# First attention of a two-layer gated cross-attention kernel: softmax sums turned by token, fewer reciprocals, and an identity product that brings them back

## Chip, cores and metric

One core of one Trainium2 chip runs the whole program in one launch. The metric is the device time in microseconds: 355.56 us, the median of three runs (354.35 to 356.33).

## What is computed

Eight sequences (b = 0 to 7) of 128 tokens by 256 features go through two layers, each an attention over a context of the same shape and a feed-forward, each with a tanh gate and a residual. This case is about the first attention. It treats features as positions: q and k are 128 channels by 256 positions, in 16 heads of 8 channels, so a head's scores are 256 x 256:

```python
dot = jnp.einsum('bhdt,bhds->bhts', q, k) / math.sqrt(HEAD_DIM)
dot = mask * dot - (1.0 - mask) * NEG
amap = jax.nn.softmax(dot, axis=-1) * mask
out = jnp.einsum('bhts,bhds->bhdt', amap, v)
x = x + jnp.tanh(g_xattn[0]) * out
```

After it come a feed-forward with quantised activations and ternary weights, a second causal attention, and a mixture of eight experts. The next layer normalisation of a block needs the whole block of x.

## The kernel before, in words

Each engine has its own instruction list, written out by hand; semaphores order them. The first attention is a software pipeline: a loop index i runs from 0 to LAST = 11 (on POOL and DVE a little further), with eight places u (0 to 7) inside on PE and ACT, and sixteen places k (two per u) on DVE. In turn i the engines work on different blocks:

- PE projects q and k of block i (L1110, L1118), computes scores for the row maxima of block i-2 (`score_for_max`, L1153, L1156), scores less the maximum of a pair of heads 30 places behind (`score_less_max`, L1184, L1188), and products with the values 32 places behind (`weigh_values`, L1206, L1217). At u = 2 it turns the maxima of block i-3 (L1161), at u = 3 it projects v of block i-3 (L1133, L1140), at u = Z_PLACE = 5 it calls `swap_sums(i - 5)` (L1221, L1234).
- DVE reduces each bank of scores to row maxima (`row_max`, L803, L810), and after k = 15 splits them into two bf16 parts (`split_maxima`, L813, L817 and L819). After row maximum k = RECIP_AT = 12 it calls `recip_sums(i - 5)` (L822, L826). In turn 11 the swap is at u = 0 and the reciprocal at k = 1; for block 7 they follow in turn 12 and behind `up(0)`. At k = 2 come the statistics of the finished x of block i-6 (L828). Turns 10 and 11 have no row maxima; `quantise_x` (L850) has fixed places there (QUANTISE_X, L255), and PE's turns of the quantised blocks too (TURN_X).
- SP stores the turned maxima to DRAM and loads them back into the rows of the stacked q (L333, L341); PE waits for that at u = 6, before the first scores less the maximum of a block.
- ACT does the exponentials (`exps`, L578, L585), and between them evicts q (L563), k, v (L599), the maxima, and at the end of turn b + 4 the bank with block b's weighted values and sums (`evac_oz`, L602, L607) into `ozs`. After turns 6 and 7 it sums the magnitudes of w1 and w2 (L556).
- POOL per turn: `split` of q and k (L402, to turn 7), the rstd of a block (L398, L399), `spread_v` (L412, L419 and L428), `attn_out` (L431), and in turns 8 and 9 the rounding of w1 and w2 (L448, L451).

Bank 7 of PSUM is shared: q and k projections, turned maxima, v, the swapped sums and later the turned x. `ozs` has two halves of 256 columns (t). In each, every slot of 8 rows holds either a head's weighted values or, in the neighbouring slot, its sum repeated over 8 rows; which of the two it is alternates with the half. `swap_sums` multiplies both halves with a permutation that exchanges neighbouring slots, so that every row of values finds its sum in PSUM, 128 x 256. DVE takes the reciprocal of all 128 x 256, and POOL in `attn_out` gates the two halves (L436, L437), adds them (L439), multiplies by the reciprocal (L441) and adds to x (L443).

After the loop, the feed-forward stage has its own loops: PE `up` (L1276), `turn_h`, `down`; DVE `hidden` (L925, L934), `hidden_scales`; POOL `round_hidden`.

Of the kernel before, what the change touches and what calls it, by code (L numbers as in the profile page):

```python
# [6 lines left out]
def gated_cross_attention_blocks(nc, x_in, ctx_in, mask_rows, mask_cols, g_xattn, g_ffn,  # L7
# [59 lines left out]
    swap = np.zeros((P, 2, P), np.float32)  # L67
    for c in range(P):
        swap[c ^ D0, (c // D0) % 2, c] = 1.0
    c_swap = nc.inline_tensor(swap, "c_swap").ap()  # L70
# [8 lines left out]
    with stack:  # L79
# [3 lines left out]
        def sem(name):  # L83
# [64 lines left out]
        swap_z = sb("swap_z", [P, 2, P])  # L148
# [7 lines left out]
        recip_z = sb("recip_z", [P, F])  # L156
# [55 lines left out]
            s_ps s_max m_parts m_ps m_rows m_stored m_stacked t_ps prob_ready o_ps o_read o_gated z_ps z_recip o_scaled v_evac x0_ready mv1_ready rstd1  # L212
# [28 lines left out]
        K_PLACE, MAXIMA_PLACE, V_PLACE, Z_PLACE = 1, 2, 3, 5  # L241
        RECIP_AT = 12
# [25 lines left out]
        def _(sp):  # L268
# [11 lines left out]
            def store_free_rows(z):  # L280

                for w in range(2):
# [10 lines left out]
                 (swap_z[:, :, :], c_swap), (slot_of[:, :], c_slot))  # L293
# [92 lines left out]
        def _(pool):  # L386
# [44 lines left out]
            def attn_out(b):  # L431

                pool.wait_ge(S["o_read"], b + 1)
                if b == 0:
                    pool.wait_ge(S["gate_ready"], 2)
                pool.tensor_tensor(even_part[:, :], ozs[:, 0:F], gate_mask[:, b, :], ALU.mult)  # L436
                pool.tensor_tensor(attn[:, :], ozs[:, F:2 * F], gate_odd[:, b, :], ALU.mult).then_inc(S["o_gated"], 1)  # L437
                pool.wait_ge(S["o_gated"], b + 1)
                link(pool.tensor_tensor(attn[:, :], attn[:, :], even_part[:, :], ALU.add))  # L439
                pool.wait_ge(S["z_recip"], b + 1)  # L440
                pool.tensor_tensor(attn[:, :], attn[:, :], recip_z[:, :], ALU.mult).then_inc(S["o_scaled"], 1)  # L441
                pool.wait_ge(S["o_scaled"], b + 1)
                pool.tensor_tensor(xs[:, b, :], xs[:, b, :], attn[:, :], ALU.add).then_inc(S["x0_ready"], 1)  # L443
# [25 lines left out]
            for i in range(NB + 6):  # L469
                if EARLY <= i < NB:  # L470
                    split(i)
                if i >= 6:
                    rstd_of(1, i - 6, "mv1_ready", i - 5, "rstd1")
                if 3 <= i < NB + 3:
                    spread_v(i - 3)
                if i == 12:
                    scale_x(0, NB - 2)
                if 5 <= i < NB + 5:
                    attn_out(i - 5)
                if i == 8:  # L480
                    round_weights(0, w1f, "w1_round")
                if i == 9:
                    round_weights(1, w2f, "w2_round")
                if i == 12:
                    scale_x(NB - 2, NB - 1)
# [293 lines left out]
        def _(dve):  # L779
# [42 lines left out]
            def recip_sums(b):  # L822
                dve.wait_ge(S["z_ps"], b + 1)
                if b:
                    dve.wait_ge(S["o_scaled"], b)
                dve.reciprocal(recip_z[:, :], PS[:, 7, 0:F]).then_inc(S["z_recip"], 1)  # L826
# [54 lines left out]
            for i in range(NB + 5):  # L881
# [5 lines left out]
                for k in range(16):  # L887
                    if k == 4 and 2 <= i < NB - 1:
                        norm_x(i + 1)
                    if 2 <= i < NB + 2:  # L890
                        row_max(i - 2, k)
                    if i >= 5 and k == (1 if i == LAST else RECIP_AT):
                        recip_sums(i - 5)
                    if i == 8 and k == 8:
                        weight_scales()
                    if i == 9 and k == 6:
                        clip_weights(w1f, "w1_round", "w1_clip")
                    if i == 10 and k == 8:
                        clip_weights(w2f, "w2_round", "w2_clip")
                    if (i, k) in QUANTISE_X:  # L900
                        quantise_x(QUANTISE_X[i, k])
                    if k == 2 and 6 <= i <= LAST:
                        stats_x0(i - 6)
                    if k == 12 and i == LAST:
                        stats_x0(NB - 2)
# [76 lines left out]
            for i in range(NB + 6):  # L982
                if 1 <= i <= NB:
                    hidden(i - 1)
                if i == 2:
                    stats_x0(NB - 1)
# [119 lines left out]
        def _(pe):  # L1106
# [3 lines left out]
            def project_q(b):  # L1110
# [3 lines left out]
                if b >= 6:  # L1114
                    pe.wait_ge(S["z_recip"], b - 5)
# [17 lines left out]
            def project_v(b):  # L1133
                pe.wait_ge(S["m_rows"], b + 1)
                if b >= 3:
                    pe.wait_ge(S["z_recip"], b - 2)
# [24 lines left out]
            def turn_maxima(b):  # L1161
# [4 lines left out]
                if b >= 3:  # L1166
                    pe.wait_ge(S["z_recip"], b - 2)
# [53 lines left out]
            def swap_sums(b):  # L1221

                pe.wait_ge(S["o_read"], b + 1)
                if b:
                    pe.wait_ge(S["z_recip"], b)
# [7 lines left out]
                for w in range(2):  # L1233
                    mm = pe.matmul(PS[:, 7, 0:F], swap_z[:, 1 - w, :], ozs[:, (1 - w) * F:(2 - w) * F],  # L1234
                                   start=(w == 0), stop=(w == 1))
                mm.then_inc(S["z_ps"], 1)

            def turn_x(b):
# [5 lines left out]
                else:  # L1244
                    pe.wait_ge(S["v_evac"], NB)
                    pe.wait_ge(S["z_recip"], NB)
# [5 lines left out]
            for i in range(LAST + 1):  # L1252
                for u in range(NP):
# [14 lines left out]
                    if i >= 5 and u == (0 if i == LAST else Z_PLACE):  # L1268
                        swap_sums(i - 5)
# [76 lines left out]
            for i in range(NB + 4):  # L1346
                if i < NB:
                    up(i)
                if i == 0:
                    swap_sums(NB - 1)  # L1350
# [165 lines left out]
```

## Time and profile before

| what | us |
|---|---|
| median of three runs (range) | 355.56 (354.35 to 356.33) |
| the profiled execution, its own time | 357.71 |
| its span in the profile | 355.9 |
| first attention's turns 5 to 11 in it, about | 62 to 162.6 |
| PE / DVE / ACT / POOL busy | 284.3 / 284.6 / 192.0 / 122.3 |

All times inside are from the start of the span. A duration is one instruction's own; PE records overlap, so that four of them take less time than their sum. An entry in square brackets at the end of a timeline line is the idle time of that engine just before, and what ended it. The chain of waits is followed back from the last instruction; its pieces give the time that each took of the path. The granted clock (PEclk) is a share of TensorE's full clock, 1.00 being 2.4 GHz and 0.50 being 1.2 GHz.

### The profile page before, as it was taken

How to read it: one execution, taken by the hardware profiler on the slowest of the kernel's cores; microseconds unless marked ns; L12 is line 12 of the kernel's file. 1: busy time of each engine (PE TensorE's matmuls, PEld its weight loads, DVE VectorE, ACT ScalarE, POOL GpSimd, SP SyncE). 2: the span in 40 equal slices, each digit the busy share in tenths (PEclk: the TensorE clock that was granted, in tenths of full speed). 3: DMA queues.
4: the chain of work that ended last, by engine and by line, in shares of the span. 5: the costliest groups of instructions: out<-in, count | busy, mean ns of one | idle time of the engine just before them, and what ended most of it. 6: DMA issues, size and time to landing. Idle time of an engine off the chain costs nothing.

```text
span 355.9 us, 6091 instructions
## 1 busy us (share of the span) xinstructions
PE 284.3 (80%) x2082; PEld 141.0 (40%) x2082; DVE 284.6 (80%) x559; ACT 192.0 (54%) x335; POOL 122.3 (34%) x196
## 2 busy tenths in 40 slices
PE   2448697789697878995695868898887899999993
PEld 1212233334242333432374525455556534444441
DVE  2478777988679999887999796889894687888885
ACT  3400267777689758786574376676655143333331
POOL 2680404174554637657568731222220000000000
PEclk9999999999999989899889999999999789999998
DMA  5697574738556000002400300000000000000000
GB/s 149 188 308 213 134 233 184 239 105 239 183 168 196 6 4 4 4 2 87 151 1 1 121 0 2 0 2 0 3 2 2 0 1 1 15 15 31 15 15 30
DMA packets 34950, 27.14 MB, mean 76 GB/s; under 512 B 3000, under 2 KB 34248, under 8 KB 34664
## 3 DMA queue, kind: packets, MB, share of 16 engines
q1 hardware_dynamic: 34920, 26.75, 24.6%
q8 instruction: 17, 0.28, 0.3%
q14 instruction: 13, 0.11, 0.1%
HBM read 19.27 MB, written 8.20 MB: 77 GB/s over the span
## 4 chain that ended last, share of the span: by engine, by line
PE 41%; DVE 22%; issue 10%; DMA 9%; SPq 7%; ACT 7%; POOL 3%; ACTq 0%; DVEq 0%; POOLq 0%
PE PS L1424 16%; DVE m L810 4%; DMA maxima<-mrows 4%; PE PS L1217 4%; DMA qk_rows<-parts 4%; PE PS L1188 4%; DVE m L977 3%; ACT wide L585 3%; DVE qst L978 3%; SPq L271 2%; PE PS L1342 2%; PE PS L1467 2%; PE PS L1371 2%; DVE recip_z L826 2%; DMA qst<-maxima 2%
## 5 line engine op out<-in xcount | busy, mean ns | idle before, releaser
L810 DVE TENSOR_REDUCE m<-PS 128x2 f32<-128x512 f32 x128 | 80.0, 681 | 17.5 <-PE PS L1156 17.0
L585 ACT ACTIVATE wide<-PS 128x512 f32<-128x512 f32 x128 | 68.6, 594 | 28.8 <-PE PS L1188 28.4
L1156 PE MATMUL PS<-kst,qst 64*128 64x256 bf16 x256 | 48.4, 311 | 8.6 <-DMA kst<-qk_rows 6.3
L1188 PE MATMUL PS<-qst,kst 64*128 64x256 bf16 x256 | 41.8, 283 | 16.0 <-DVE m L810 7.7
L1217 PE MATMUL PS<-wide,vz 128*32 128x256 f32 x512 | 42.3, 405 | 1.7 <-ACT ozs L607 1.4
L762 ACT ACTIVATE hr<-hr 128x512 f32<-128x512 f32 x32 | 20.2, 630 | 41.4 <-DVE hr L1041 41.4
L1424 PE MATMUL PS<-w1f,xt 128*128 128x512 f32 x64 | 34.6, 624 | 0.0
L1424 PE MATMUL PS<-w2f,xt 128*128 128x512 f32 x64 | 33.9, 612 | 0.0
L1188 PEld LDWEIGHTS PS<-qst,kst 64*128 64x128 bf16 x256 | 16.5, 96 | 42.8 <-ACT wide L585 20.1
L1041 DVE TENSOR_TENSOR hr<-PS,wide 128x512 f32<-128x512 f32 x32 | 22.1, 690 | 10.2 <-PE PS L1424 9.0
L1085 DVE SCALAR_TENSOR_TENSOR acc<-hr,gates,acc 128x256 f32<-128x256 f32 x56 | 26.9, 481 | 1.2
L716 ACT ACTIVATE qst<-qst 128x1024 f32<-128x1024 f32 x16 | 16.9, 1054 | 17.8 <-DVE qst L978 17.8
L1156 PEld LDWEIGHTS PS<-kst,qst 64*128 64x128 bf16 x256 | 17.1, 100 | 19.7 <-DVE m L810 10.0
L977 DVE TENSOR_REDUCE m<-PS 128x8 f32<-128x1024 f32 x16 | 19.5, 1220 | 6.7 <-PE PS L1342 6.7
L407 POOL TENSOR_TENSOR rest<-nat,parts 128x512 f32<-128x512 f32 x8 | 9.2, 1155 | 42.9 <-ACT parts L572 32.7
L1371 PE MATMUL PS<-ident,qst 128*128 128x128 f32 x128 | 17.0, 276 | 5.8 <-ACT wide L723 5.4
L789 DVE BATCH_NORM_STATS2 stats<-xs 128x6 f32<-128x256 f32 x32 | 13.3, 416 | 9.8 <-DMA xs<-in_x 8.7
L398 POOL TENSOR_SCALAR var_eps<-mv 128x1 f32<-128x1 f32 x32 | 7.7, 240 | 37.7 <-DVE mv L790 37.3
L978 DVE TENSOR_TENSOR qst<-PS,m 128x1024 f32<-128x1024 f32 x16 | 19.6, 1224 | 0.5
L723 ACT ACTIVATE wide<-PS 128x1024 f32<-128x1024 f32 x16 | 16.4, 1027 | 5.9 <-PE PS L1371 5.9
L1424 PEld LDWEIGHTS PS<-w2f,xt 128*128 128x128 f32 x64 | 12.7, 199 | 16.4 <-issue 16.4
L399 POOL TENSOR_TENSOR rstd<-var_eps,power 128x1 f32<-128x1 f32 x32 | 18.3, 573 | 2.7
(141 smaller groups left out, 532.4 us busy)
## 6 DMA issues: line engine op xcount, KB each, us to landing
qst<-qk_rows SPq DMA_DIRECT2D x7, 512.0 KB, 4.1
kst<-qk_rows SPq DMA_DIRECT2D x7, 512.0 KB, 5.5
qk_rows<-parts SPq DMA_DIRECT2D x8, 384.0 KB, 2.7
qk_rows<-parts SPq DMA_DIRECT2D x8, 256.0 KB, 3.1
qk_rows<-parts SPq DMA_DIRECT2D x8, 128.0 KB, 3.3
gate_mask<-in_mask_rows SPq DMA_DIRECT2D x1, 1024.0 KB, 8.8
w1f<-in_w_t SPq DMA_DIRECT2D x1, 1024.0 KB, 7.2
w2f<-in_w_t SPq DMA_DIRECT2D x1, 1024.0 KB, 7.8
```

Of the source, the lines that this page charges most:

```text
L585: act.activation(prob[:, u % 4, 2 * F * e:2 * F * (e + 1)], PS[:, RING + n % RING, :], ACT.Exp, scale=SCALE0).then_inc(S["prob_ready"], 1)
L762: act.activation(he[:, n % 2, :], hb[:, n % 2, :], ACT.Gelu_apprx_tanh).then_inc(S["e_gelu"], 1)
L810: dve.tensor_reduce(m32[:, :, e, pr], PS[:, n % RING, :].rearrange("p (w s) -> p w s", w=2), AX.X, ALU.max, negate=True).then_inc(S["s_max ...
L977: link(dve.tensor_reduce(m1[:, b % 2, hf, :], s, AX.X, ALU.max))
L978: dve.tensor_tensor(dif[:, b % 2, hf * NH2:(hf + 1) * NH2, :], s, m1[:, b % 2, hf, :].unsqueeze(2).broadcast_to([P, NH2, P]), ALU.subtract)\
L1041: dve.tensor_tensor(hb[:, n % 2, :], PS[:, n % 4, :], eb[:, 512 * c:512 * (c + 1)], ALU.add)\
L1085: dve.scalar_tensor_tensor(out=acc[:, b % 2, :], in0=h, scalar=g, in1=acc[:, b % 2, :], op0=ALU.mult, op1=ALU.add).then_inc(S["e_acc"], 1)
L1156: mm = pe.matmul(PS[:, n % RING, tt * F:(tt + 1) * F], qst[head, z, pr, tt * P:(tt + 1) * P], kst[head, z, pr, :], start=True, stop=True)
L1188: mm = pe.matmul(PS[:, RING + n % RING, st * F:(st + 1) * F], kst[head, z, pr, st * P:(st + 1) * P], qst[head, z, pr, :], start=True, stop ...
L1217: mm = pe.matmul(PS[32 * j:32 * j + 32, 6, what * F:(what + 1) * F], w[:, c0:c0 + 32], p, start=(g == 0), stop=(g == 7), skip_group_check= ...
L1371: mm = pe.transpose(PS[:, 4 + h // 4, (h % 4) * P:(h % 4 + 1) * P], dif[:, b % 2, hf * NH2 + h, :], ident[:, :])
L1424: mm = pe.matmul(PS[:, q, :], xt[:, b, c, :], ew[c][:, 2 * q:2 * q + 2, :].rearrange("p e d -> p (e d)"), start=(c == 0), stop=(c == FC - 1))
```

## The change

`swap_sums` becomes `turn_sums`: the block in `ozs` is now the stationary operand (128 columns = 128 tokens t) and a small 0/1 matrix of 16 columns per half the moving one. The result is 128 tokens by 2 x 16 sums, one column per head. DVE takes the reciprocal of 32 columns, copies them out to 256 columns (each repeated 8 times), and a new PE step `spread_sums` multiplies that by the identity, which turns it back: reciprocals at the values' rows, 128 x 256, in bank 7. DVE multiplies (`scale_out`) instead of POOL. On POOL the gating and adding moves into `gate_out`, at the head of the turn; `attn_out` keeps the last addition. Places change: the sums at u = 4, the spread at u = 5, the reciprocal at k = 9, the scaling at k = 12 (in turn 11: u = 0 and 3, k = 1 and 3). What waited for `z_recip` on PE waits for `o_scaled`.

```diff
-    swap = np.zeros((P, 2, P), np.float32)
-    for c in range(P):
-        swap[c ^ D0, (c // D0) % 2, c] = 1.0
-    c_swap = nc.inline_tensor(swap, "c_swap").ap()
+    sum_rows = np.zeros((P, 2, H0), np.float32)
+    for g in range(H0):
+        sum_rows[(g ^ 1) * D0, g % 2, g] = 1.0
+    c_sums = nc.inline_tensor(sum_rows, "c_sums").ap()
...
-        K_PLACE, MAXIMA_PLACE, V_PLACE, Z_PLACE = 1, 2, 3, 5
-        RECIP_AT = 12
+        K_PLACE, MAXIMA_PLACE, V_PLACE, Z_PLACE = 1, 2, 3, 4
+        RECIP_AT, SCALE_AT = 9, 12
...
-            def attn_out(b):
+            def gate_out(b):
 
                 pool.wait_ge(S["o_read"], b + 1)
                 if b == 0:
                     pool.wait_ge(S["gate_ready"], 2)
+                if b:
+                    pool.wait_ge(S["x0_ready"], b)
                 pool.tensor_tensor(even_part[:, :], ozs[:, 0:F], gate_mask[:, b, :], ALU.mult)
                 pool.tensor_tensor(attn[:, :], ozs[:, F:2 * F], gate_odd[:, b, :], ALU.mult).then_inc(S["o_gated"], 1)
                 pool.wait_ge(S["o_gated"], b + 1)
-                link(pool.tensor_tensor(attn[:, :], attn[:, :], even_part[:, :], ALU.add))
-                pool.wait_ge(S["z_recip"], b + 1)
-                pool.tensor_tensor(attn[:, :], attn[:, :], recip_z[:, :], ALU.mult).then_inc(S["o_scaled"], 1)
+                pool.tensor_tensor(attn[:, :], attn[:, :], even_part[:, :], ALU.add).then_inc(S["o_summed"], 1)
+
+            def attn_out(b):
+
                 pool.wait_ge(S["o_scaled"], b + 1)
                 pool.tensor_tensor(xs[:, b, :], xs[:, b, :], attn[:, :], ALU.add).then_inc(S["x0_ready"], 1)
...
             for i in range(NB + 6):
+                if 5 <= i < NB + 5:
+                    gate_out(i - 5)
                 if EARLY <= i < NB:
                     split(i)
...
-                dve.reciprocal(recip_z[:, :], PS[:, 7, 0:F]).then_inc(S["z_recip"], 1)
+                link(dve.reciprocal(recip_z[:, :], PS[:, 7, 0:2 * H0]))
+                dve.tensor_copy(recip_wide[:, :, :], recip_z[:, :].unsqueeze(2).broadcast_to([P, 2 * H0, D0]))\
+                    .then_inc(S["z_recip"], 1)
+
+            def scale_out(b):
+                dve.wait_ge(S["z_spread"], b + 1)
+                dve.wait_ge(S["o_summed"], b + 1)
+                dve.tensor_tensor(attn[:, :], attn[:, :], PS[:, 7, 0:F], ALU.mult).then_inc(S["o_scaled"], 1)
...
+                    if 5 <= i <= LAST and k == (3 if i == LAST else SCALE_AT):
+                        scale_out(i - 5)
...
+                if i == 1:
+                    scale_out(NB - 1)
...
-                for w in range(2):
-                    mm = pe.matmul(PS[:, 7, 0:F], swap_z[:, 1 - w, :], ozs[:, (1 - w) * F:(2 - w) * F],
-                                   start=(w == 0), stop=(w == 1))
+                for tt in range(2):
+                    for w in range(2):
+                        mm = pe.matmul(PS[:, 7, tt * H0:(tt + 1) * H0], ozs[:, w * F + tt * P:w * F + (tt + 1) * P],
+                                       sum_of[:, w, :], start=(w == 0), stop=(w == 1))
                 mm.then_inc(S["z_ps"], 1)
+
+            def spread_sums(b):
+
+                pe.wait_ge(S["z_recip"], b + 1)
+                for tt in range(2):
+                    mm = pe.matmul(PS[:, 7, tt * P:(tt + 1) * P],
+                                   recip_wide[:, tt * H0:(tt + 1) * H0, :].rearrange("p g d -> p (g d)"), ident[:, :],
+                                   start=True, stop=True)
+                mm.then_inc(S["z_spread"], 1)
...
                     if i >= 5 and u == (0 if i == LAST else Z_PLACE):
-                        swap_sums(i - 5)
+                        turn_sums(i - 5)
+                    if i >= 5 and u == (3 if i == LAST else Z_PLACE + 1):
+                        spread_sums(i - 5)
...
                 if i == 0:
-                    swap_sums(NB - 1)
+                    turn_sums(NB - 1)
+                    spread_sums(NB - 1)
```

The waits of `turn_sums`, `project_q`, `project_v`, `turn_maxima` and `turn_x` on `z_recip` become waits on `o_scaled` with the same counts. SP loads `c_sums` where it loaded `c_swap`.

## Rows read from the trace of the kernel before

**Rows 1.** The page: busy time of each engine and its instructions
```profile
PE 284.3 (80%) x2082; PEld 141.0 (40%) x2082; DVE 284.6 (80%) x559; ACT 192.0 (54%) x335; POOL 122.3 (34%) x196
```

**Rows 2.** Busy by stretch, turns 6, 9 to 11: us, busy, PEclk, DMA
```profile
77.50:93.20 15.70, 12.52 (x142) 5.54 (x143) 12.71 (x23) 11.13 (x24) 8.54 (x12) 1.00 0.64 190
...
123.10:138.60 15.50, 12.83 (x139) 5.34 (x140) 13.90 (x21) 9.20 (x18) 7.75 (x11) 0.89 0.01 3
138.60:152.40 13.80, 12.32 (x114) 4.84 (x110) 12.52 (x26) 11.71 (x23) 9.25 (x12) 0.88 0.01 4
152.40:162.60 10.20, 9.24 (x99) 3.58 (x99) 7.83 (x19) 8.08 (x18) 5.89 (x9) 1.00 0.01 2
```

**Rows 3.** Timeline, turn 6 and start of 7: start us, us, what
```profile
90.26 0.28 PE L1188 MATMUL PS<-qst,kst 64*128 64x256 bf16 x1 [1.29 <-DMA qst<-maxima]
...
90.75 2.20 ACT L585 ACTIVATE wide<-PS 128x512 f32<-128x512 f32 x4 [2.45 <-PE PS L1188]
...
91.38 0.28 PE L1188 MATMUL PS<-qst,kst 64*128 64x256 bf16 x1
...
93.31 1.92 ACT L556 ACTIVATE hr<-w1f 128x2048 f32<-128x2048 f32 x1
...
96.76 0.67 PE L1124 MATMUL PS<-cs,wk 128*128 128x256 f32 x2 [1.44 <-issue]
```

**Rows 4.** Timeline at 77.5 and around 124 to 127 us
```profile
77.50 0.67 PE L1116 MATMUL PS<-xn,wq 128*128 128x256 f32 x2 [0.67 <-DVE recip_z L826]
...
124.20 1.98 POOL L451 TENSOR_SCALAR w1f<-w1f,wscale 128x2048 f32<-128x2048 f32 x1
...
127.15 0.37 PE L1188 MATMUL PS<-qst,kst 64*128 64x256 bf16 x1 [2.15 <-DVE m L810]
```

**Rows 5.** Chain of waits, 115 to 166 us: start us, us, what
```profile
115.76 0.64 PE PS L1140 x4
...
118.62 1.06 PE PS L1234 x4
...
120.68 0.76 DVE recip_z L826
...
124.44 1.77 DVE mparts L819
...
155.27 1.76 DVE recip_z L826
...
160.88 0.74 POOL attn L441
...
165.87 1.75 DVE recip_z L826
```

**Rows 6.** Groups by shape, 60:215: busy us, mean ns | idle before
```profile
L826 DVE RECIPROCAL recip_z<-PS 128x256 f32<-128x256 f32 x8 | 14.0, 1748 | 1.2 <-PE PS L1234 1.2
...
L1234 PE MATMUL PS<-ozs,swap_z 128*128 128x256 f32 x32 | 9.0, 402 | 0.0
...
L441 POOL TENSOR_TENSOR attn<-attn,recip_z 128x256 f32<-128x256 f32 x8 | 5.8, 728 | 6.4 <-DVE recip_z L826 6.3
...
L1140 PE MATMUL PS<-wv,cs 128*128 128x128 f32 x24 | 4.8, 327 | 0.0
```

**Rows 7.** Instructions of one line, whole span: duration ns min/median/max
```profile
L848 DVE RECIPROCAL amax<-amax x16: 162/164/165, 144.6 to 196.9; 128x1 f32<-128x1 f32 x16
...
L862 DVE TENSOR_SCALAR rest<-xn,amax x8: 352/446/737, 144.8 to 174.6; 128x256 f32<-128x256 f32 x8
...
L819 DVE TENSOR_TENSOR mparts<-m,mparts x8: 191/192/1846, 32.7 to 141.2; 128x32 bf16<-128x32 f32 x8
...
L1009 DVE TENSOR_TENSOR attn<-PS,rz x8: 424/425/425, 222.3 to 276.1; 128x256 f32<-128x256 f32 x8
```

**Rows 8.** Timeline of the router's products on PE, 128 x 8 columns
```profile
278.97 0.61 PE L1411 MATMUL PS<-rw,xt 128*128 128x8 f32 x4 [0.47 <-ACT xt L734]
...
280.33 1.49 PE L1411 MATMUL PS<-rw,xt 128*128 128x8 f32 x8 [0.47 <-ACT xt L734]
```

More of the change, by code:

```diff
@@ L147, in gated_cross_attention_blocks @@
         vz = sb("vz", [P, 2, 2, VW])
-        swap_z = sb("swap_z", [P, 2, P])
+        sum_of = sb("sum_of", [P, 2, H0])
         slot_of = sb("slot_of", [P, 2])
@@ L155, in gated_cross_attention_blocks @@
         prob = wide[:, :].rearrange("p (a f) -> p a f", a=4)
-        recip_z = sb("recip_z", [P, F])
+        recip_z = sb("recip_z", [P, 2 * H0])
+        recip_wide = sb("recip_wide", [P, 2 * H0, D0])
         attn = sb("attn", [P, F])
@@ L211, in gated_cross_attention_blocks @@
             xn_ready q_ps k_ps v_ps nat_ready hi_ready rest_ready mid_ready v_ready split_chain split_ready stored stacked_even stacked_odd half_stacked vz_ready
-            s_ps s_max m_parts m_ps m_rows m_stored m_stacked t_ps prob_ready o_ps o_read o_gated z_ps z_recip o_scaled v_evac x0_ready mv1_ready rstd1
+            s_ps s_max m_parts m_ps m_rows m_stored m_stacked t_ps prob_ready o_ps o_read o_gated o_summed z_ps z_recip z_spread o_scaled v_evac x0_ready mv1_ready rstd1
             dve_chain
@@ L292, in _ @@
                  (g_raw[:, 0:2], bcast(g_xattn, P)), (g_raw[:, 2:4], bcast(g_ffn, P)),
-                 (swap_z[:, :, :], c_swap), (slot_of[:, :], c_slot))
+                 (sum_of[:, :, :], c_sums), (slot_of[:, :], c_slot))
             load("ld_v", (wv[:, :], wv_t), (bv[:, :], bcast(bv_in, P)))
@@ L1114, in project_q @@
                 if b >= 6:
-                    pe.wait_ge(S["z_recip"], b - 5)
+                    pe.wait_ge(S["o_scaled"], b - 5)
                 pe.matmul(PS[:, 7, 0:F], wq[:, :], xn[:, b % 2, :], start=True, stop=True).then_inc(S["q_ps"], 1)
@@ L1135, in project_v @@
                 if b >= 3:
-                    pe.wait_ge(S["z_recip"], b - 2)
+                    pe.wait_ge(S["o_scaled"], b - 2)
                 if b == 0:
@@ L1166, in turn_maxima @@
                 if b >= 3:
-                    pe.wait_ge(S["z_recip"], b - 2)
+                    pe.wait_ge(S["o_scaled"], b - 2)
                 if b == NB - 3:
@@ L1219, in weigh_values, with turn_sums @@
                 mm.then_inc(S["o_ps"], 1)
-            def swap_sums(b):
+            def turn_sums(b):
                 pe.wait_ge(S["o_read"], b + 1)
                 if b:
-                    pe.wait_ge(S["z_recip"], b)
+                    pe.wait_ge(S["o_scaled"], b)
                 pe.wait_ge(S["nat_ready"], 2 * min(b + 6, NB))
@@ L1245, in turn_x @@
                     pe.wait_ge(S["v_evac"], NB)
-                    pe.wait_ge(S["z_recip"], NB)
+                    pe.wait_ge(S["o_scaled"], NB)
                     pe.wait_ge(S["a_bf"], b)
```

## The prediction, made blind

> **What bounds the kernel now.** The busy shares come first: PE and DVE are both at 80% of the span, ACT at 54%, POOL at 34% [rows 1]. No engine is full, so a microsecond saved counts only in a stretch where its engine is what the others wait for. The busy time by stretch shows the first attention in five turns of its loop (I write turn i for the loop index i): DVE is busy 12.7 of 15.7 us in turn 6, 13.9 of 15.5 in turn 9, but only 7.8 of 10.2 in turn 11, where PE has 9.2 [rows 2]. So the bound moves: DVE with waits in the turns with row maxima (i up to 9), PE in turns 10 and 11, where DVE has no maxima left.
>
> The timeline then tells what ends the waits. In turn 6 PE stands 1.29 us for the maxima's trip through DRAM, and ACT has been idle 2.45 us when its four exponentials come; behind them stand the weight sum (1.92 us) and the q eviction, and PE's k projection waits 1.44 us for that [rows 3]. There DVE's reciprocal is not the bound. It is elsewhere: PE's q projection waited 0.67 us for it at 77.5, and the chain runs through it at 120.68 and on, over the row maxima behind it, to the split of the maxima, which took 1.77 us while POOL's 1.98 us rounding of w1, begun at 124.20, was running; PE then stood 2.15 us [rows 4, 5]. The granted clock was 0.89 in turn 9 and 0.88 in turn 10, 1.00 around them [rows 2]. The tail chain passes through the reciprocals of blocks 6 and 7 and a POOL multiplication [rows 5].
>
> **The parts, and their prices.** Eight blocks each pay this.
> - DVE loses a reciprocal over 256 columns: 1748 ns, 14.0 us in all [rows 6]. It gains one over 32. One column takes 164 ns [rows 7], so a column costs (1748-164)/255 = 6.2 ns and 32 cost about 0.36 us (bounds 0.16 and 0.5).
> - It gains a copy 32 to 256 columns, SBUF to SBUF. Nearest is a one-input operation of 256 columns in SBUF, 352 ns at least, 737 at most [rows 7]; I take 0.40, since its inner step of zero is new, with bounds 0.2 and 1.9 (the split's 1.85 at its longest [rows 7]).
> - It gains a product with PSUM over 256 columns: 425 ns [rows 7]. With the wait between the two linked operations (0.05) DVE goes from 1.75 to 1.24 us: 0.5 us less per block. More matters where it lies: 0.8 us of it is now at k=9, ahead of the stand for the maxima's trip, and only 0.42 after k=12, where 1.75 stood.
> - PE loses two products of 256 columns, four records (402 ns each, overlapped) and 1.06 us of the chain [rows 5, 6]. It gains four products of 16 columns. They load the 128-column weights eight times. The router's products are the same with 8 columns: four records 0.61 us, eight 1.49 with a gap between two calls [rows 8]. I take 1.1 (bounds 0.9 and 1.5). So this part costs what the old one did. It gains two identity products of 128 columns, like the v projection's four records: 327 ns each, overlapped, 0.64 us on the chain [rows 5, 6]. PE pays 0.65 us more per block.
> - POOL loses one multiplication, 728 ns, eight times [rows 6]. Its three gating operations move to the head of its turn, ahead of split, the rstd, spread_v, scale_x. In turns 5 to 7 split has to wait for ACT's parts anyway, so their 2.2 us (three of the same 0.73) hide in POOL's idle time; from turn 8 there is no split. What hides them is gone only if the evicted block comes late.
> - The c_swap load of 128 KB becomes 16 KB; SP issues the same count of DMAs in the same order. Between 0 and 0.4 us; I take nothing, as the head waits on other transfers.
> - Waits: DVE now stands at k=9 for turn_sums and at k=12 for spread_sums, with the row maxima queued behind it; PE stands at spread_sums for DVE's copy, with the next scores queued behind. PE's guards on bank 7 wait for the scaled result rather than the reciprocal; that is 0.42 us after row maximum 12 instead of 1.75. PE does scores and a weighing between the two new steps (1.12 us, from the scores at 90.26 to those at 91.38 [rows 3]), and DVE needs 0.36+0.05+0.40 plus events, about 1.0. They fit, barely.
>
> **Sum, turn by turn.** Turn 5: the q projection finds its bank free; DVE lost 0.75 of the saving waiting at k=9. Gain 0.3. Turns 6 and 7: turn_sums, the copy and the identity product lie before the maxima land (PE stood 1.29 us), but behind it ACT's queue is the chain [rows 3], so DVE's 1.3 us there buys nothing: 0.1 more. Turn 8: no sum on ACT any more, and the chain runs through DVE. Row maxima 13 to 15 end about 1 us sooner, and attn_out of block 3, now one addition, frees POOL 2.1 us sooner, so the rounding of w1 starts at about 122.1 and ends at 124.1. The split is still blocked, but to 124.3 rather than 126.2. Gain 1.4, and PE's stand shrinks; I add 0.5 for the part at the low clock that goes. That makes 2.3 us at the start of turn 10. There PE sets the pace: minus 0.65, and minus 0.65 in turn 11. The hand-over to the feed-forward: reciprocal 7 goes from 1.75 to 0.81 before hidden(0) (0.95), the chain through reciprocal 6 and the POOL product shortens by about 0.4, and up(1) now stands behind spread_sums(7), which costs 0.65: plus 0.7. From there each stage only shifts. 2.3 - 1.3 + 0.7 = **1.7 us less**.
> The profiled execution took 357.71 us (span 355.9), 2.15 above the median of the three runs, so the sum gives 356.0 for it and **353.9** against the median. About 0.5% (1.8 us) is what a measurement of this kernel can tell from no change; the forecast lies just within.
>
> **A rule against the change.** The split of the maxima took 192 ns in the median and 1846 at most, in turn 8 beside POOL's rounding of w1 [rows 4, 5, 7]: some DVE operations stand still while POOL works. The new copy may be one of them, and POOL's work at k=9 is spread_v and the rstd. The Trainium skill, page "SBUF — State Buffer", section "SBUF: two separate sides", says that DVE and GpSimd share one port pair by an exclusive lock for a whole instruction, and names the fp32 copy from SBUF to SBUF as one that takes it. By that rule the copy both waits and makes POOL wait.
>
> **The rivals.**
> - *The copy blocks PE (slower).* Place: spread_sums, in turns 5 and 8 to 12, where no DMA stand covers it. Price: the copy at 0.74 or more instead of 0.40, behind a POOL operation of 0.73 under way, so about 0.6 us more on PE in each of six places: 3.6 against 1.7, hence 357.5. It decides from a wait of 0.3 us per place. For it: the margin above is 0.1 us, and the longest copies' kin [rows 7]. Against: gating moved away from that time, and POOL is idle two thirds of the span. This is also what the cited rule would give. Chance 0.15.
> - *The clock stays up (faster by more).* A mean of 0.89 over 15.5 us is 3.4 us at 1.2 GHz, 0.88 over 13.8 is 3.3 us [rows 2]; at 2.4 GHz half would go, 1.7 each. The first dip follows PE's 2.15 us stand. If both dips go, 2 to 2.5 us more than I took: 351.7. Against: the second dip comes in a turn paced by ACT and PE, where idle stays. Chance 0.22.
> - *Nothing arrives (no change).* ACT's queue in 6 and 7 and the locked split hold the turns; the products in 10 and 11 eat the rest: 355.3. For it: ACT's queue [rows 3]. Chance 0.13.
> - *The change doesn't do what it says:* PE's four small products could need 1.5 us; that is 0.4 x 8 with most hidden, inside my range.
>
> **The numbers.** The forecast has 0.50; its own range is 352.4 to 355.4, and a little less than half of it lies beyond 0.5%. Faster: 0.22 from it and 0.22 from the clock, 0.44. Same: 0.28 and 0.13, 0.41. Slower: 0.15. The range runs to the clock's case with its bounds (350.8) and to the blocked copy (357.4).
>
> **What would show it.** Right: the 32-column reciprocal near 0.36 us; the copy near 0.4 and the product near 0.42; four 16-column products near 1.1; no wait of the q projection for the reciprocal; the rounding of w1 starting before the maxima's split, which ends soon after it; turns 10 and 11 each longer by 0.65; hidden(0) earlier by over 2 us against the start of the attention and hidden(1) by 1.7. Wrong: PE waiting over 0.3 us at spread_sums, the copy over 0.7, DVE standing at k=9 longer than its old stand at k=12, or the end of turn 9 not 2 us earlier.

## The result, and the profile after

The changed kernel took 358.61 us in the median (358.14 to 358.98, four runs), the kernel before 354.96 beside it (four runs): a ratio of 1.0095, 95% interval 1.0052 to 1.0139. In a later session the two gave 360.19 against 355.69: 1.0111 (1.0074 to 1.0148). Medians are over all runs, while a ratio leaves out slow runs, those more than 1.5% above the fastest of the same kernel, so it need not be the quotient of two medians. The change is slower by about 1%, 3.4 to 4 us, where 1.7 us less was forecast.

The page of the changed kernel, busy time of each engine:

```profile
PE 284.7 (80%) x2136; PEld 146.8 (41%) x2146; DVE 280.0 (78%) x575; ACT 192.5 (54%) x335; POOL 116.2 (33%) x188
```

PE has 0.4 us more, DVE 4.6 us less, POOL 6.1 us less than in [rows 1]. So work was taken away, and the time rose. Next, busy time by stretch as in [rows 2] (us, PE, PEld, DVE, ACT, POOL busy, granted clock, DMA share, GB/s; the stretches are the old kernel's turns, so they are a clock here and no longer exact turns):

```profile
77.50:93.20 15.70, 14.06 (x168) 6.87 (x166) 14.42 (x26) 12.27 (x25) 8.37 (x12) 1.00 0.63 189
93.20:109.40 16.20, 13.74 (x140) 6.53 (x132) 11.58 (x22) 11.83 (x24) 7.21 (x11) 0.79 0.62 183
...
123.10:138.60 15.50, 12.80 (x158) 5.91 (x150) 15.17 (x27) 10.99 (x22) 8.56 (x12) 1.00 0.02 4
138.60:152.40 13.80, 11.83 (x126) 5.30 (x126) 10.35 (x29) 12.64 (x26) 8.02 (x11) 1.00 0.01 4
152.40:162.60 10.20, 9.80 (x106) 4.85 (x103) 4.94 (x17) 7.71 (x16) 3.61 (x7) 1.00 0.01 2
```

The two low entries of [rows 2], 0.89 and 0.88, are gone in this profile, as a rival had it, and there is a new one of 0.79 in turn 7. The change is not shown to be the reason: in the changed kernel's second profile the clock is 0.50 again around 127 and 144 us. DVE's busy time in the last stretch fell from 7.83 to 4.94 us while PE's rose from 9.24 to 9.80. The groups that answer to [rows 5, 6] (busy us, mean ns, then idle before and its releaser):

```profile
L1252 PE MATMUL PS<-sum_of,ozs 128*128 128x16 f32 x64 | 8.4, 264 | 0.0
...
L1260 PE MATMUL PS<-ident,recip_wide 128*128 128x128 f32 x32 | 6.2, 321 | 4.4 <-DVE recip_wide L833 4.4
...
L823 DVE CAST mparts<-m 128x32 bf16<-128x32 f32 x6 | 4.5, 746 | 0.2
...
L825 DVE TENSOR_TENSOR mparts<-m,mparts 128x32 bf16<-128x32 f32 x6 | 3.5, 591 | 0.2
...
L839 DVE TENSOR_TENSOR attn<-attn,PS 128x256 f32<-128x256 f32 x8 | 3.3, 414 | 3.0 <-PE PS L1260 2.9
...
L833 DVE COPY recip_wide<-recip_z 128x256 f32<-128x256 f32 x8 | 3.0, 372 | 0.3
...
L832 DVE RECIPROCAL recip_z<-PS 128x32 f32<-128x32 f32 x8 | 2.8, 354 | 4.8 <-PE PS L1252 4.8
```

The reader sees that the prices were right: the reciprocal 354 ns (0.36 forecast), the copy 372 (0.40), the product with PSUM 414 (425), eight records of small products 1.00 us on the chain. PE's stand for the copy is 4.4 us in all. Two more lines matter, those of the split of the maxima. The same groups in the kernel before, where the two roundings on POOL lengthened only the subtraction:

```profile
L819 DVE TENSOR_TENSOR mparts<-m,mparts 128x32 bf16<-128x32 f32 x6 | 4.4, 730 | 0.2
...
L817 DVE CAST mparts<-m 128x32 bf16<-128x32 f32 x6 | 1.1, 186 | 0.2
```

Over the six turns the split took 5.5 us before and takes 8.0 now. In turns 8 and 9, beside the roundings, it is no longer than it was (1.76 us against 1.97 and 2.03). The growth is in turns 5 to 7: 0.71 and 0.67 us instead of 0.18 and 0.19. POOL and DVE at the end of DVE's turn 5 show the meeting, each operation of the split ending together with one of the gating operations:

```profile
78.05 0.73 POOL L439 TENSOR_TENSOR even_part<-ozs,gate_mask 128x256 f32<-128x256 f32 x1 [0.96 <-ACT ozs L613]
78.74 0.74 POOL L440 TENSOR_TENSOR attn<-ozs,gate_odd 128x256 f32<-128x256 f32 x1
```

```profile
78.11 0.71 DVE L823 CAST mparts<-m 128x32 bf16<-128x32 f32 x1
78.85 0.67 DVE L825 TENSOR_TENSOR mparts<-m,mparts 128x32 bf16<-128x32 f32 x1
```

Where the 4.4 us lie, the timelines of POOL, DVE and PE at the hand-over to the feed-forward show (ACT's last eviction is at 161.47):

```profile
162.15 0.73 POOL L439 TENSOR_TENSOR even_part<-ozs,gate_mask 128x256 f32<-128x256 f32 x1 [3.20 <-ACT ozs L613]
162.83 0.74 POOL L440 TENSOR_TENSOR attn<-ozs,gate_odd 128x256 f32<-128x256 f32 x1
163.65 0.72 POOL L442 TENSOR_TENSOR attn<-attn,even_part 128x256 f32<-128x256 f32 x1
164.35 0.23 POOL L399 TENSOR_SCALAR var_eps<-mv 128x1 f32<-128x1 f32 x1
164.66 0.56 POOL L400 TENSOR_TENSOR rstd<-var_eps,power 128x1 f32<-128x1 f32 x1
```

```profile
161.51 0.18 DVE L796 BATCH_NORM_AGGREGATE mv<-stats 128x2 f32<-128x6 f32 x1
165.25 0.43 DVE L799 TENSOR_SCALAR xn<-xs,mv,rstd 128x256 f32<-128x256 f32 x1 [3.56 <-POOL rstd L400]
...
167.21 0.29 DVE L833 COPY recip_wide<-recip_z 128x256 f32<-128x256 f32 x1
167.42 1.28 DVE L949 SCALAR_TENSOR_TENSOR wide<-PS,inv,b 128x1024 f32<-128x1024 f32 x1
...
170.53 1.28 DVE L949 SCALAR_TENSOR_TENSOR wide<-PS,inv,b 128x1024 f32<-128x1024 f32 x1 [1.29 <-PE PS L1316]
```

```profile
167.56 1.23 PE L1260 MATMUL PS<-ident,recip_wide 128*128 128x128 f32 x4 [4.37 <-DVE recip_wide L833]
168.58 2.84 PE L1316 MATMUL PS<-w1q,xq 128*128 128x512 bf16 x8
```

The statistics of block 6 are ready at 161.69 (161.51 + 0.18). POOL runs the three gating operations of block 7 first, because they now head its turn, and the rstd of block 6 only at 164.35. DVE stands 3.56 us for it, everything behind it is late, the identity product of block 7 waits 4.37 us with the second up-projection queued behind it, both run long, and the second hidden layer waits 1.29 us more. In the kernel before, with the last eviction at 162.74, both hidden layers follow each other:

```profile
167.53 2.37 DVE L934 SCALAR_TENSOR_TENSOR wide<-PS,inv,b 128x1024 f32<-128x1024 f32 x2
```

So the first hidden layer comes 5.95 us after the last eviction, where it came 4.79 us after it.

From the timelines of the profiles, distances that don't depend on when the run's head ended: from ACT's eviction of block 1 to that of block 7 (turns 6 to 11), and from there to POOL's first rounding of the hidden layer (the hand-over).

| kernel | turns 6 to 11, us | hand-over, us |
|---|---|---|
| before, two profiles | 85.6, 86.8 | 9.7, 9.7 |
| changed, two profiles | 84.1, 86.8 | 12.9, 12.9 |
| before, gating first on POOL (b4) | 89.5 | 12.1 |
| before, identity product added (b5, all places; b8, turns 5 to 9) | 86.6; 86.1 | 9.7; 9.7 |
| before, narrow reciprocal (b6) | 82.5 | 7.3 |
| before, rounding after the split (b9; with an early bias, b10) | 83.6; 82.4 | 9.7; 9.4 |
| changed, rstd first (e1) | 84.5 | 9.4 |
| e1, gating after the split (e5) | 83.8 | 10.7 |
| e5, rounding after the split (e6; with an early bias, e10) | 85.1; 81.2 | 10.5; 9.0 |
| e6 without the identity product (e12) | 81.3 | 7.7 |

The hand-over is the same to 0.1 us in both profiles of the kernel before and of the changed one, and 3.2 us longer in the changed one: nearly the whole loss. Not all of that is POOL's order. e1 and e5 have the same order there, but PE's second up-projection ran at a granted clock of 1.00 in e1 and took 1.89 us, and at 0.50 in e5, where it took 3.62 us, after the same stand of 2.2 us:

```profile
162.96 0.71 PE L1262 MATMUL PS<-ident,recip_wide 128*128 128x128 f32 x4 [2.21 <-DVE recip_wide L835]
163.51 1.89 PE L1318 MATMUL PS<-w1q,xq 128*128 128x512 bf16 x8
```

```profile
165.20 1.22 PE L1264 MATMUL PS<-ident,recip_wide 128*128 128x128 f32 x4 [2.22 <-DVE recip_wide L837]
166.21 3.62 PE L1320 MATMUL PS<-w1q,xq 128*128 128x512 bf16 x8
```

In the changed kernel this stretch ran at 0.50 for most of its length in both profiles. So of the 3.5 us between it and e1, some 2.2 to 2.4 are the order and 1.1 to 1.4 the clock (an estimate from e5 and e6). The turns scatter by 1 to 3 us, and the clock dips at places that differ in part between profiles of one kernel; so ratios of many runs have to price those.

### The profile page after: what moved, and what is told of

It reads as the page before. It is cut to its first block, busy times and chain, and to the rows that moved or that the text cites. A ratio compares the mean times of both kernels' runs of the same rounds, so it can differ in the third digit from the quotient of the medians.

```text
span 357.2 us, 6224 instructions
## 1 busy us (share of the span) xinstructions
PE 284.7 (80%) x2136; PEld 146.8 (41%) x2146; DVE 280.0 (78%) x575; ACT 192.5 (54%) x335; POOL 116.2 (33%) x188
## 4 chain that ended last, share of the span: by engine, by line
PE 44%; DVE 20%; issue 10%; ACT 8%; DMA 8%; SPq 7%; POOL 2%; ACTq 0%; DVEq 0%; POOLq 0%
PE PS L1454 13%; PE PS L1234 6%; PE PS L1205 4%; ACT wide L591 4%; DMA qk_rows<-parts 4%; DMA maxima<-mrows 3%; DVE m L992 3%; DVE qst L993 3%; DVE m L816 3%; PE PS L1371 3%; SPq L272 3%; PE PS L1401 2%; PE PS L1497 2%; PE PS L1252 2%; DVE amax L955 2%
## 5 line engine op out<-in xcount | busy, mean ns | idle before, releaser
L1454 PE MATMUL PS<-w1f,xt 128*128 128x512 f32 x64 | 32.8, 594 | 0.0
L1454 PE MATMUL PS<-w2f,xt 128*128 128x512 f32 x64 | 32.7, 592 | 0.0
L1371 PE MATMUL PS<-kst,nat 64*128 64x512 f32 x64 | 18.7, 662 | 0.0
```

The lines of the kernel that those rows point to most:

```text
L1371: mm = pe.matmul(PS[:, 2 * hf + q, :], qt[rows, b % 2, hf, :], kz[rows, b % 2, hf, :, :].rearrange("p v s -> p (v s)"), start=False, stop= ...
L1454: mm = pe.matmul(PS[:, q, :], xt[:, b, c, :], ew[c][:, 2 * q:2 * q + 2, :].rearrange("p e d -> p (e d)"), start=(c == 0), stop=(c == FC - 1))
```

## The experiments

Each ratio is to the kernel before, run on the same chip in the same session, with its 95% interval.

**e1: one rstd ahead of the gating.** POOL's order in turn 12 only:

```diff
-                if 5 <= i < NB + 5:
+                if 5 <= i < NB + 4:
                     gate_out(i - 5)
...
                     scale_x(0, NB - 2)
+                if i == NB + 4:
+                    gate_out(i - 5)
```

> The changed kernel with one move on POOL: in turn 12 the three gating operations of block 7 stand behind the rstd of block 6 and the scale of x instead of ahead of them. Theory A (order and clock): in the changed profile DVE stood 3.56 us for that rstd, whose statistics were ready at 161.69 and which ran at 164.35 behind the gating; it now runs at about 161.8, the reciprocal of block 7 starts 2.4 us sooner, the first hidden layer too, and the time falls from 358.6 by 1.5 to 2.4 us, less if the granted clock stays low around the first two products of the feed-forward. Theory B (the round trip over the identity product costs the time in every turn): this order does not matter, since DVE or PE would then stand for something else; the time stays within 0.5 us of 358.6.

1.0052 (1.0004 to 1.0101), median 357.12 us. The changed kernel stood at 1.0095 and 1.0111, so 0.4 to 0.6% went, 1.5 to 2.1 us, though the intervals overlap; what is certain is the place in the timeline. POOL and DVE in its timeline:

```profile
159.35 0.23 POOL L399 TENSOR_SCALAR var_eps<-mv 128x1 f32<-128x1 f32 x1 [2.84 <-DVE mv L798]
159.66 0.56 POOL L400 TENSOR_TENSOR rstd<-var_eps,power 128x1 f32<-128x1 f32 x1
...
160.51 0.76 POOL L439 TENSOR_TENSOR even_part<-ozs,gate_mask 128x256 f32<-128x256 f32 x1
```

```profile
159.07 0.18 DVE L798 BATCH_NORM_AGGREGATE mv<-stats 128x2 f32<-128x6 f32 x1
160.25 0.43 DVE L801 TENSOR_SCALAR xn<-xs,mv,rstd 128x256 f32<-128x256 f32 x1 [1.00 <-POOL rstd L400]
...
162.83 1.27 DVE L951 SCALAR_TENSOR_TENSOR wide<-PS,inv,b 128x1024 f32<-128x1024 f32 x1
```

The rstd starts 0.10 us after the statistics end, DVE stands 1.00 us instead of 3.56, and the first hidden layer comes 3.8 us after the last eviction instead of 5.95. Theory A's account of the order holds.

**e2: the second up-projection ahead of the last identity product.** On top of e1:

```diff
                 if i == 0:
                     turn_sums(NB - 1)
+                if i == 1:
                     spread_sums(NB - 1)
...
-                if i == 1:
+                if i == 2:
                     scale_out(NB - 1)
```

> As the kernel with the rstd moved, and in addition PE does the second block's up-projection before the identity product of block 7, and DVE the second hidden layer before the scaling of block 7. Theory A: PE no longer stands (4.37 us in the changed profile) between the first and the second up-projection; the second hidden layer follows the first without the 1.29 us stand; against the kernel with the rstd moved alone another 0.5 to 1.3 us goes, so 355 to 356.5. Theory B: no difference to that kernel beyond 0.5 us.

1.0069 (1.0025 to 1.0113): nothing gained over e1. The last addition to x of block 7 came 6.67 us after the last eviction instead of 5.48: what PE won, block 7's own chain over POOL lost.

**e3: PE kept busy in turn 7.** In the changed kernel PE is early in turn 7 and ACT is not, so it stands longer for the k projection than in [rows 3] (1.44 us), and the clock falls:

```profile
92.82 0.64 PE L1234 MATMUL PS<-wide,vz 128*32 128x256 f32 x8
95.92 1.19 PE L1141 MATMUL PS<-cs,wk 128*128 128x256 f32 x2 [2.46 <-issue]
97.05 0.39 PE L1205 MATMUL PS<-qst,kst 64*128 64x256 bf16 x1
```

The scores behind it show 0.39 us where [rows 3] has 0.28. The edit fills the stand:

```diff
+                if b == NB - 1:
+                    n = 16 * (b - 2) + 2
+                    pe.wait_ge(S["s_max"], n - RING + 1)
+                    for _ in range(3):
+                        pe.matmul(PS[:, n % RING, 0:F], wk[:, :], cs[:, b, :], start=True, stop=True)
```

> The changed kernel plus three more products of 128x256 (about 0.6 us each) on PE in turn 7, ahead of its wait for the k projection, into a bank that the next scores overwrite; their results are not used. Theory A: PE's stand of 2.46 us there is filled, the granted clock stays at 1.00 through 94 to 102 us where it was 0.50, and the eviction of block 3 comes at about 107.7 instead of 109.81; the time falls by 1 to 2 us although work is added. Theory B and everyone who thinks that the clock dip has another origin: the dip stays, the k projection comes at the same time or later, the time is the same or up to 0.5 us longer.

1.0101 (1.0058 to 1.0143), median 359.64: no gain. Its busy time by stretch:

```profile
93.00:99.00 6.00, 4.96 (x50) 2.58 (x46) 4.42 (x10) 4.80 (x10) 1.67 (x4) 1.00 0.94 273
...
111.00:117.00 6.00, 6.00 (x48) 2.26 (x45) 4.60 (x9) 3.95 (x9) 0.79 (x2) 0.50 0.55 148
```

In this one profile the clock stayed at 1.00 where it had fallen, and was 0.50 from 111 to 117 us. That isn't shown to be the work of the filling: e2, whose instructions up to there are the changed kernel's, had no dip in turn 7 without it, and the kernel before and the changed one each had a dip at 110 to 117 us in their second profiles. What is shown is that the filling brings no time. The clock is no cause of the difference between the two kernels as a whole either: in one session its mean was 0.962 over the 12 runs of the changed kernel and 0.962 over the 29 of the kernel before.

**b4: only POOL's order, in the kernel before.** `attn_out` is cut in two at the wait for the reciprocal, and the first part heads the turn, as in the change.

```diff
+            def attn_out(b):
+
                 pool.wait_ge(S["z_recip"], b + 1)
...
             for i in range(NB + 6):
+                if 5 <= i < NB + 5:
+                    gate_out(i - 5)
```

> The kernel before, with only POOL's order as in the change: gating and adding of a block at the head of the turn, the multiplication by the 256-column reciprocal and the last addition at the old place. Theory A: the rstd of block 6 goes behind the gating of block 7 here too, from 163.19 to about 165.5, quantising and the first hidden layer follow, so the time rises by 1.5 to 2.4 us over the kernel before. Theory B: the order costs nothing by itself; the time stays within 0.5 us of the kernel before.

1.0254 (1.0191 to 1.0317), median 362.77 us against 354.92: three times what theory A allowed. The hand-over accounts for 2.4 us, as theory A said. The rest led to the second cause; the split's two operations in it (duration ns min/median/max):

```profile
L824 DVE CAST mparts<-m x8: 181/182/754, 32.3 to 145.8; 128x32 bf16<-128x32 f32 x8
...
L826 DVE TENSOR_TENSOR mparts<-m,mparts x8: 191/660/1761, 32.5 to 146.0; 128x32 bf16<-128x32 f32 x8
```

In turns 5 to 7 they took 0.75 and 0.66 us, since POOL's gating now starts just when DVE splits the maxima; the rounding of w1 started at 128.7 where it had started at 124.2. How much of the remainder is the lower clock (0.950 in the mean of its runs, 0.968 for the kernel before) stays open, and so does what lengthened it beyond the 3 us or so of the split.

**c1, c2: both kernels again.**

> The kernel before, unchanged, for a second profile: times of one and the same kernel scatter by several us, and one profile of each can't tell a habit from a chance. Everyone expects the same time as before within 0.3%; theory A also that the granted clock dips at other places than in the first profile (126 to 131 and 144 to 148 us).

1.0001 (0.9963 to 1.0039). The clock dipped at 65, 110 and 127 us. The last is one of the old places; the old dip at 144 us is gone and the other two are new.

> The changed kernel, unchanged, on the same chip as the next two. Theory A: about 358.5, 3.5 over before, and in its profile the rstd of block 6 again behind the gating of block 7, with DVE idle for about 3.5 us, whatever the clock did. Theory B the same time, with the loss spread over the turns.

1.0111, as told above; the hand-over was 12.89 us against 12.88, and DVE stood 3.55 us for the rstd, so this part is a habit.

**b5 and b8: PE's product alone.** Added to the kernel before in all eight places, and with `range(2 if b < 5 else 0)` in five:

```diff
+                for tt in range(2):
+                    pe.matmul(PS[:, 7, tt * P:(tt + 1) * P], ozs[:, tt * P:(tt + 1) * P], ident[:, :],
+                              start=True, stop=True)
```

> The kernel before with a pair of identity products of 128 columns added ahead of each swap of the sums (overwritten by the swap): the change's extra work on PE alone, with no extra wait. Forecast's price: 0.65 us each, hidden in turns 6 and 7 by the maxima's trip, so 3 to 4 us of eight times 0.65 on the path at most: +2.5 to +3.5 us. Rival (PE's cost is hidden except in turns 10 and 11, as the forecast summed it): +1.3 to +2.

1.0054 (1.0011 to 1.0096), 1.9 us. The hand-over in its profile is 9.7 us as before.

> The kernel before with the pair of added identity products in turns 5 to 9 only; in all eight places they cost 1.9 us in the median, 2.5 at equal clock. The forecast's account (hidden in 5 to 9, full price in 10, 11 and at the hand-over): at most 0.3 us here. Theory C (PE's extra 0.65 is on the path in most turns, as row maxima come ring by ring from PE): 1 to 2 us.

1.0080 (1.0036 to 1.0124). Five places seem to cost no less than eight, within the intervals. The forecast had put nothing there, and the interval leaves out no change: at least part of PE's 0.65 us is on the path in turns 5 to 9.

**b6: DVE's saving alone**, 1.4 us per block at the old place; the first attention is then not normalised as in the reference:

```diff
-                dve.reciprocal(recip_z[:, :], PS[:, 7, 0:F]).then_inc(S["z_recip"], 1)
+                dve.reciprocal(recip_z[:, 0:2 * H0], PS[:, 7, 0:2 * H0]).then_inc(S["z_recip"], 1)
```

> The kernel before with the reciprocal taken over 32 of the 256 columns and the rest of its tile a constant set once (so the first attention's output is not normalised as in the reference): DVE's saving alone, 1.4 us per block, at the old place, with POOL and PE as before. Forecast's view: the turns with row maxima gain where DVE is the bound, 2 to 4 us in all. Rival: PE's stand behind ACT only grows by what DVE gives back, the gain is under 1 us, since after turns 5 to 7 the chain runs through ACT and through the maxima's trip.

0.9872 (0.9816 to 0.9929), 4.6 us less by the ratio and 3.8 between the medians, for 11.2 us less on DVE. So a microsecond of DVE in this place is worth 0.34 to 0.41 of itself on the mean. It isn't worth the same everywhere: the hand-over became 2.4 us shorter, with the reciprocals of blocks 6 and 7 on the path around it [rows 5], and the six others brought the rest. The change's own DVE saving in the same operations is 14.0 - (2.8 + 3.0 + 3.3) = 4.9 us, worth 1.7 to 2.0 us by the mean rate (an estimate), and the split's longer operations (8.0 us in six turns against 5.5) hand half of the 4.9 back.

**e5 and e6: POOL waits for the split.** In e5 the gating, on top of e1; in e6 also the rounding of w1 and w2; b9 is the rounding's wait in the kernel before.

```diff
                 if 5 <= i < NB + 4:
+                    if 1 <= i - 2 <= NB:
+                        pool.wait_ge(S["m_parts"], 2 * (i - 2))
                     gate_out(i - 5)
...
+                if i in (8, 9):
+                    pool.wait_ge(S["m_parts"], 2 * (i - 1))
                 if i == 8:
                     round_weights(0, w1f, "w1_round")
```

> The changed kernel with the rstd of block 6 ahead of the gating of block 7 (as in the first experiment), and in every turn from 5 to 10 POOL's gating waits until DVE has split the maxima. New theory C (three additive causes: POOL's order in turn 12, the lock between POOL's gating and DVE's split of the maxima in every turn, and PE's identity product, against a DVE saving that is smaller than forecast): in the changed profile the two split operations took 0.71 and 0.67 us in turns 5 to 7 where the kernel before had 0.18 and 0.19; here they take 0.18 and 0.19 again, DVE gets 1.0 us back per turn, the time falls by 1 to 2.5 us below that of the first experiment (1.0052 of before), to 0.998 to 1.002 of before. Rival (the lock costs nothing, since PE waits for ACT there): the operations are short again and the ratio stays at 1.005.

1.0033 (0.9990 to 1.0077), median 355.62 us. The split in e5, then in e6:

```profile
L827 DVE CAST mparts<-m x8: 181/182/1085, 32.4 to 138.7; 128x32 bf16<-128x32 f32 x8
...
L829 DVE TENSOR_TENSOR mparts<-m,mparts x8: 191/192/194, 32.7 to 139.8; 128x32 bf16<-128x32 f32 x8
```

```profile
L829 DVE CAST mparts<-m x8: 181/182/183, 32.6 to 139.5; 128x32 bf16<-128x32 f32 x8
...
L831 DVE TENSOR_TENSOR mparts<-m,mparts x8: 191/192/193, 32.8 to 139.8; 128x32 bf16<-128x32 f32 x8
```

The operations are short again, except beside the rounding in e5. The ratio lies 0.2% below that of e1 and the intervals overlap widely: the price of the gating's meeting with the split is not resolved, and the expected 1 to 2.5 us are not shown.

> As the one before, and POOL's rounding of w1 and w2 waits for DVE's split of the maxima too. Theory C: the splits of turns 8 and 9, 1.76 us in all the profiles so far, come down to 0.37, and another 0.5 to 2 us goes: 0.992 to 0.999 of before. Rival: PE is paced by ACT and its own work there, or the clips and the rstd behind the later rounding become late: no change against the one before.

0.9977 (0.9928 to 1.0027), median 355.07: 0.6% below e5, with overlapping intervals.

> The kernel before with one edit: POOL's rounding of w1 and w2 waits for DVE's split of the maxima. It prices the lock alone, which the kernel before has in two places (1.76 and 1.85 us instead of 0.19). Theory C: the two splits shrink to 0.37 us each, PE's stand of 2.15 us behind the first goes, and the time falls by 1.5 to 3 us. Rival (idle elsewhere absorbs it): under 0.5 us.

0.9969 (0.9934 to 1.0004): 1.1 us by the ratio and 1.6 between the medians, at or below the low end of what was expected, and the interval just reaches no change. In its profile both splits beside the roundings took 0.37 us again, and PE's longest stand for the row maxima there was 1.2 us instead of 2.1.

**e12: the reordered changed kernel without its identity product** (the calls of `spread_sums` are left out, so the output of the first attention is not the reference's).

> The reordered changed kernel (gating and rounding behind the split, rstd ahead of the gating in turn 12) without its identity product: the scaling multiplies by what is in the bank, so the first attention's output is not the reference's. It shows what the product costs inside the change, with PE's wait for the copy. Theory C (three additive causes): as much as the same product cost when added to the kernel before, 0.5 to 0.8% (1.9 to 2.8 us), so 0.990 to 0.993 of before where the reordered kernel has 0.998. Rival (in the changed kernel the product lies in a shadow at u = 5): under 0.3%.

0.9853 (0.9802 to 0.9904), median 350.14 us. Against e6 that is 1.2%, 4.4 us, more than either expectation, though with both intervals it is anything from 0.5 to 1.9%. It is not the price of PE's time alone: with the product go PE's stand for the copy and DVE's wait for the product before the scaling. In the profiles 2.8 of the 4.4 us are at the hand-over (10.5 to 7.7), where PE had stood 2.2 us for the copy, and the same product added there with no wait (b5) had cost nothing.

**e10 and b10: equal orders, both schemes.** The second bias is gated in turn 10:

```diff
+                if i == 10:
+                    pool.wait_ge(S["ld_rest"], 96)
+                    pool.tensor_scalar(b2_gated[:, :], b2[:, :], tg[:, 2:3], None, ALU.mult).then_inc(S["b2_ready"], 1)
```

> The reordered changed kernel, and POOL gates the second bias (0.95 us) in turn 10 instead of between the rstd of block 7 and the first rounding of the hidden layer. That operation is on the chain at 171.41 in the kernel before. Theory: the first rounding comes 0.95 us sooner and the whole feed-forward with it, 0.2 to 0.3% below the reordered kernel, so about 0.995 of before. Rival: DVE's scales of the hidden layer are the bound there; no change.

0.9972 (0.9937 to 1.0007): the 0.2% it should add to e6 can't be seen.

> The kernel before with both reorderings that don't need the change: the rounding behind the split, the second bias gated in turn 10. Theory: 0.2 to 0.3% below the kernel with the rounding alone (0.997), so 0.994 of before: as fast as or faster than the reordered changed kernel, which would show that the change itself brings nothing once the orders are equal. Rival: the changed kernel's side wins by over 0.3%.

0.9946 (0.9909 to 0.9983), median 353.29 us. It is the fastest kernel with the reference's output, 0.5% below the kernel before, and it has nothing of the change in it. With equal orders on POOL the old scheme is ahead by 0.1 to 0.3%, within the intervals of both.

## Why the prediction was wrong

**The step that failed first** is the one on POOL: the three gating operations ahead of "split, the rstd, spread_v, scale_x", said to hide in POOL's idle time because split waits anyway, "from turn 8 there is no split". It argued about split alone and never placed the rstd of block 6, which stood in the same list. It even named the condition, that the evicted block comes late, and didn't look in turn 12, where it does: the gating waits for ACT's eviction (162.15) and holds that rstd until 164.35. The forecast had hidden(0) 2 us earlier; it came 1.2 us later after the last eviction. For the whole hand-over the forecast had 0.7 us less; it took 3.2 us more. With the rstd moved back it took 9.4 us (e1), no longer than before, or 10.5 to 10.7 at the low clock (e6, e5), and 0.4 to 0.6% of the time returned.

**The same move failed a second time,** through the lock that the prediction itself had named. It looked for it at the new copy. The copy took 295 ns in the median and 651 at most, and PE's products had no stand ahead of the identity product in turns 5 to 11: of 4.4 us, 4.37 are at the hand-over. So the rival "the copy blocks PE" was right in its sign and wrong in its place and mechanism. The one who met it was the old split: 0.71 and 0.67 us instead of 0.18 and 0.19. By the Trainium skill, page "SBUF — State Buffer", section "SBUF: two separate sides", a GpSimd operation and a DVE operation in a 2-port mode shut each other out for the whole instruction, and so do a DVE operation with two SBUF inputs and a GpSimd operation that reads SBUF. The split's subtraction is of the second kind, its cast behaves like the first, and the traces agree (in e6, where they no longer meet, 182 and 192 ns). That this happens is shown; its price is not resolved: 0.2% for the gating's part (e5 against e1) and 0.3 to 0.6% for the rounding's (b9; e6 against e5), each with an interval that includes no change.

**The term that was mis-sized** is PE's identity product. The forecast had 0.65 us in each of turns 10, 11 and the hand-over, nothing in 5 to 9, where it should lie before the maxima's trip or between two DVE steps. Its own duration was right; its place on the path was not: 0.8% from the five turns alone (b8). At the hand-over it was the wait and not the product that cost: the added product cost nothing there (b5), while inside the change it stood behind the copy. Product and waits together were 1.2% (e12 against e6).

**What was right:** all four prices of new operations; that the q projection no longer waits for a reciprocal; the DVE saving in sign, though 1.4 us per block give 3.8 to 4.6 us in all and the change saves only a part of that. The turns came out near the forecast: it had turns 6 to 11 shorter by 0.7 us, and they were shorter by 1.5 in the first pair of profiles and by nothing in the second. That is luck in part, as the product in turns 5 to 9 and the meeting with the split were not in the sum. The forecast that w1's rounding would start sooner held (it began at 123.6, not 124.2) by 0.6 us, not by 2.1, since turn 7 was late.

**The sum as measured:** POOL's order in turn 12 +0.4 to 0.6%, its meeting with the split +0.2%, the identity product with its waits +1.2%. The change as a whole is +1.0 to 1.1%, so -0.9% is left for the narrower reciprocal with what comes with it. Each of these carries an interval of 0.6% or more either way, so only the order's place in the timeline and the sign of the product and of the reciprocal are firm.

## What to carry to other kernels

Before an operation is moved on an in-order engine, list everything that it is moved past in every turn, the first and last ones above all, with the time at which each of those is ready; one that is ready and short behind one that waits is where to look first. Ask of each moved operation on POOL what DVE does at its new time. And before a scheme is judged by its engine totals, add its extra work alone to the old kernel, and take its saving alone: here +0.5 to 0.8% and -1.3%. The waits that come with the extra work are not in that: with them the product was 1.2%.

## What the runs showed of the hardware

The granted clock dipped at places that differ in part between two profiles of the same instructions: at 127 and 144 us in one of the kernel before, at 65, 110 and 127 in the other. Runs of the kernel before reached from 350.28 to 359.22 us, so a single profile's turns can't be compared to better than 2 us. The distance from the last eviction to the first rounding repeated within 0.1 us for the kernel before and for the changed one. It is not free of the clock everywhere: with the same order on POOL it was 9.4 us where the second up-projection ran at 1.00 and 10.7 us where it ran at 0.50.
